# Cross-attention and an FP4-rounded gated MLP: weight units regrouped, two conversion buffers added, first chunk's and last tile's order changed

## The chip, the cores and the metric

The kernel runs on one core of a Trainium2 chip. The core's engines run their own instruction streams side by side and meet through semaphores: TensorE (PE in the profile, its weight loads apart as PEld), VectorE (DVE), ScalarE (ACT), GpSimd (POOL) and SyncE (SP), which issues most of the transfers. The metric is the device time of one execution in microseconds, median over the runs; lower is better.

## The reference, cut to what matters

```python
x = x + tanh(g_xattn) * attention(layernorm(x), ctx, ctx)   # x (2, 2048, 512), ctx (2, 128, 256), 16 heads of 32
x = x + tanh(g_ffn) * ffn(layernorm(x))

def fp4_quant_dequant(x):          # blocks of 16 along the last dimension
    scale = max(max(abs(block)) / 6, 1e-12)
    return GRID[searchsorted(MID, abs(block / scale))] * sign(block) * scale

def ffn(x):                        # w_gate, w_up: 1408 x 512, w_down: 512 x 1408 as used
    h = silu(fp4_linear(x, w_gate)) * fp4_linear(x, w_up)
    return fp4_linear(h, w_down)   # fp4_linear rounds both of its operands to the FP4 grid
```

Both weights and activations of the gated MLP are rounded to a grid of eight magnitudes per block of 16. So the kernel has to round three weight matrices once, and the activations of each token tile.

## The kernel before, in words

Every product is made of float16 pieces: a float32 operand is split into a high part (a float16 copy, made by ScalarE) and a low part (the float32 value less the high one, made by POOL or VectorE).

The program has two parts. **Part 1** goes over the 4096 tokens in eight *chunks* of 512 (`body(i)`, i = 0 to 7; each engine has a program of its own with a function of that name, so the order of work on an engine is written out by hand and every meeting of two engines is a semaphore). In a chunk TensorE transposes the normalised rows of the next chunk, makes its q (`q_product`, 64 products), makes scores for the row maxima (`max_scores`, sixteen steps of four products, each read by VectorE's `maximum`, L1154), scores for the exponentials, the sums with v (`attend`), and the output projection. POOL computes the layer norm's statistics (`norm_stats`), VectorE normalises (`normalise`, L1141) and makes the low parts of the transposed rows (`x_low`, L1135). The q rows of a chunk are *stacked*: DMAs copy the high part, the low part and the high part again into three groups of 32 partitions of `qs`, so that one product of 98 rows makes a score. For chunk 0 that is done by twelve row DMAs in the first chunk's prologue (SyncE's `stack_rows`, L269, eight of them; ScalarE issues the four for the low part).

Between these steps the weights of the MLP are rounded, in 34 *units* of 128 rows: 22 for gate and up (512 wide), then 12 for down (512 or 384 wide, written `w_unit<-in_L_ffn_w_down_dram` in transfers). `UNITS_OF` says how many units each chunk takes. In its chunk a unit is loaded by SyncE (`load_unit`, L290) into one of six buffers (`w_unit`, the unit's slot), multiplied by the reciprocal scales on POOL (`unit_scaled`, L497), given its magnitude by ScalarE (`unit_magnitude`), rounded by two instructions of VectorE (`unit_rounded`, L1221 and L1223) and multiplied by the scale on POOL (`unit_back`, L502). In the next chunk it is split into high and low parts (`unit_high`, `unit_low`) and transposed by a DMA (`cross_unit`, L303). A gate or up unit lands in the table of weights that the MLP uses. A down unit lands in its own, now free, `w_unit` buffer, and is then stored to memory (`store_unit`, L309), from where part 2 reads it. `exchange(i)` issues these transfers in SyncE's queue, in the order crossing, store, load:

```python
                        if 2 <= n < len(out_) + 2 and n - 2 < len(in_) and out_[n - 2].down:
                            sp.wait_ge(w_st[n - 2], 16 * stores(out_[n - 2]))
                            load_unit(in_[n - 2])
```

The prologue also finds the block maxima of the gate matrix (`gate_maxima(0, 5)`, L1227), scale factors for the other weight matrices (a chain of small instructions up to L1405, on which ScalarE's high part of the output projection, `woh`, waits at L1004) and the low part of the q weights (`wql`, L1383, two halves).

**Part 2** (the function `ffn`) takes 32 *tiles* of 128 tokens. Each goes through normalising, rounding, gate and up products (L1769), the hidden activation in three column groups c = 0, 1, 2 (512, 512, 384 wide), their rounding, and the down products (L1815). VectorE finds a group's block maxima (`hidden`), scales it (`h_scaled`: `hs` L1930, the reciprocal `hrc`, and `h` times `hrc`, L1937), and rounds it (`h_rounded`, L1947 and L1950) after ScalarE has put the magnitude into a bank. `row_scale` (L1956 to L1967) finds one scale per row; with its result `hsn` POOL multiplies the groups back (L1727). ScalarE and POOL split them into high and low parts, SyncE transposes them (L1690), and TensorE makes the down products, which VectorE adds to the residual `yr` (L1973); SyncE stores it. In the last tile nothing of a next tile lies behind this chain.

## Time and profile before

| | |
|---|---|
| median of 3 runs | 1060.67 us (1060.37 to 1061.9) |
| the profiled execution | 1059.13 us |
| its span (first to last instruction) | 1057.3 us |
| granted TensorE clock, mean over the span | 0.995 of full speed |
| busy: PE | 1030.3 us (97%), 6416 instructions |
| busy: PEld (weight loads, beside PE) | 515.4 us (49%) |
| busy: DVE | 916.4 us (87%), 1958 instructions |
| busy: ACT | 454.5 us (43%), 754 instructions |
| busy: POOL | 537.2 us (51%), 587 instructions |
| share of the chain that ended last | PE 75%, DVE 10%, POOL 5%, issue 4%, ACT 3%, DMA 2% |

The first feed-forward tile's work stands near 374 us of the span, ahead of it the eight chunks. A share of busy time is a mean over stages with different limits, so it says which engine to look at and not what an edit in one stage is worth. Times in the rows below are counted from the span's start.

### The profile page before, as it was taken

To read this page: it belongs to the slowest core of one execution; us is meant where nothing else is said; L and a number is where in the kernel's file an instruction comes from. 1 tells how busy PE (TensorE), PEld (TensorE's weight loads), DVE (VectorE), ACT (ScalarE), POOL (GpSimd) and SP (SyncE) were. 2 spreads that over 40 slices of the span, in tenths; PEclk is the share of its full clock that TensorE was granted. 3 is DMA by queue.
4 is the path that set the end of the run, shared out by engine and by line. 5 is a ranking of instruction groups with operands and counts; after the bars stand their busy time and mean duration, and the time that the engine had idled before them with its cause. 6 is when DMAs were issued, how large, how long until landed. Compare 5 with 4: busy or idle time off the path is not lost.

```text
span 1057.3 us, 18548 instructions
## 1 busy us (share of the span) xinstructions
PE 1030.3 (97%) x6416; PEld 515.4 (49%) x6416; DVE 916.4 (87%) x1958; ACT 454.5 (43%) x754; POOL 537.2 (51%) x587
## 2 busy tenths in 40 slices
PE   6899999999999999999999999999999999999998
PEld 4445545545455544444444444444444444444443
DVE  6789999898897589999998999889998999899974
ACT  4764665766665533333333333333333333333331
POOL 5466487696585144454445444544354434543442
PEclk8999999999999999999999999999999999999999
DMA  8757777877787733333323333333324233423232
GB/s 300 214 157 261 183 190 172 196 200 183 191 207 165 227 87 79 86 90 81 96 68 91 81 78 86 85 87 76 88 77 94 67 97 77 92 70 97 57 79 74
DMA packets 229404, 131.77 MB, mean 125 GB/s; under 512 B 179037, under 2 KB 196201, under 8 KB 229098
## 3 DMA queue, kind: packets, MB, share of 16 engines
q1 hardware_dynamic: 225106, 124.56, 46.6%
q10 hardware_dynamic: 4248, 6.56, 1.9%
q8 instruction: 29, 0.48, 0.2%
q14 instruction: 21, 0.17, 0.1%
HBM read 57.42 MB, written 19.66 MB: 73 GB/s over the span
## 4 chain that ended last, share of the span: by engine, by line
PE 75%; DVE 10%; POOL 5%; issue 4%; ACT 3%; DMA 2%; ACTq 1%; SPq 0%; POOLq 0%; DVEq 0%
PE bank L1769 37%; PE bank L1815 19%; PE bank L670 5%; PE bank L752 5%; PE bank L780 2%; PE bank L703 2%; PE bank L786 2%; PE bank L766 2%; DVE nm L1154 1%; POOL ohl L472 1%; DMA xc<-in_x_dram 1%; ACT probs_out L1076 1%; POOL h L1727 1%; DVE st L1123 1%; PE bank L648 1%
## 5 line engine op out<-in xcount | busy, mean ns | idle before, releaser
L1769 PE MATMUL bank<-gate_up,qf 128*128 128x512 f16 (+1 forms) x2304 | 463.9, 361 | 0.0
L1769 PEld LDWEIGHTS bank<-gate_up,qf 128*128 128x128 f16 x2304 | 224.7, 98 | 231.2 <-issue 0.4
L1815 PE MATMUL bank<-down_w,h_across 128*128 128x512 f16 x1056 | 233.1, 379 | 2.2 <-DMA h_across<-h_parts 1.4
L1727 POOL TENSOR_TENSOR h<-h,hsn 128x512 f32<-128x512 f32 (+1 forms) x96 | 93.2, 985 | 139.8 <-DVE hsn L1967 139.8
L1815 PEld LDWEIGHTS bank<-down_w,h_across 128*128 128x128 f16 x1056 | 103.1, 98 | 124.0 <-DVE yr L1973 1.8
L1868 ACT ACTIVATE bank<-h 128x512 f32<-128x512 f32 (+1 forms) x96 | 54.3, 565 | 232.0 <-DVE h L1937 228.1
L1735 POOL TENSOR_TENSOR h_parts<-h,h_parts 128x512 f16<-128x512 f32 (+1 forms) x96 | 101.8, 1074 | 0.0
L1859 ACT CAST h_parts<-h 128x512 f16<-128x512 f32 (+1 forms) x96 | 55.9, 583 | 101.4 <-POOL h L1727 101.4
L1154 DVE TENSOR_REDUCE nm<-bank 128x4 f32<-128x512 f32 x128 | 82.6, 685 | 9.7 <-PE bank L703 9.4
L1550 POOL TENSOR_TENSOR xc<-xc,xs 128x512 f32<-128x512 f32 x32 | 33.9, 1058 | 109.9 <-DVE xc L1545 109.9
L1917 DVE TENSOR_TENSOR h<-sg,bank 128x512 f32<-128x512 f32 (+1 forms) x96 | 61.1, 636 | 26.8 <-ACT sg L1848 26.8
L752 PE MATMUL bank<-woh,ohl 128*128 128x512 f16 x256 | 82.5, 379 | 0.0
L1076 ACT ACTIVATE probs_out<-bank,small 128x512 f32<-128x512 f32 x128 | 76.8, 694 | 7.6 <-PE bank L766 7.5
L1848 ACT ACTIVATE sg<-bank,w_powers 128x512 f32<-128x512 f32 (+1 forms) x96 | 61.9, 645 | 41.8 <-PE bank L1769 41.7
L1503 POOL TENSOR_TENSOR f_lt<-f_lt,w_powers 128x1 f32<-128x1 f32 x32 | 17.3, 541 | 100.2 <-DVE f_lt L1497 100.2
L1937 DVE TENSOR_TENSOR h<-h,hrc 128x512 f32<-128x512 f32 (+1 forms) x96 | 64.0, 666 | 3.3
L1950 DVE SCALAR_TENSOR_TENSOR h<-bank,h 128x512 f32<-128x512 f32 (+1 forms) x96 | 62.1, 647 | 3.3
L1920 DVE TENSOR_REDUCE ham<-h 128x32 f32<-128x512 f32 (+1 forms) x96 | 61.6, 642 | 3.3
L1947 DVE SCALAR_TENSOR_TENSOR h<-bank,h 128x512 f32<-128x512 f32 (+1 forms) x96 | 61.3, 639 | 3.0 <-ACT bank L1868 3.0
L703 PE MATMUL bank<-ks,qs 98*128 98x128 f16 x512 | 49.9, 221 | 2.8 <-issue 2.2
L1566 POOL TENSOR_TENSOR xhl<-xc,xhl 128x512 f16<-128x512 f32 x32 | 37.0, 1157 | 25.7 <-ACT xhl L1559 25.7
L703 PEld LDWEIGHTS bank<-ks,qs 98*128 98x128 f16 x512 | 37.7, 98 | 25.3 <-issue 3.6
(205 smaller groups left out, 1589.4 us busy)
## 6 DMA issues: line engine op xcount, KB each, us to landing
qs<-qh SPq DMA_DIRECT2D x64, 128.0 KB
xr<-in_x_dram SPq DMA_DIRECT2D x16, 512.0 KB, 4.3
x_after_attention<-xr SPq DMA_DIRECT2D x32, 256.0 KB, 3.0
xc<-x_after_attention SPq DMA_DIRECT2D x32, 256.0 KB, 3.0
yr<-x_after_attention SPq DMA_DIRECT2D x32, 256.0 KB, 3.0
out_dram<-yr SPq DMA_DIRECT2D x32, 256.0 KB, 2.0
xc<-in_x_dram SPq DMA_DIRECT2D x6, 1024.0 KB, 5.2
qs<-ql SPq DMA_DIRECT2D x28, 128.0 KB
```

The source lines that it names most:

```text
L703: m = mm(max_bank(i, n)[:, g * LKV:(g + 1) * LKV], qs[p][0:ROWS, h, t * P:(t + 1) * P], ks[0:ROWS, h, p, :], start=g == 0, stop=True, skip ...
L752: m = mm(bank[t % 2][:], a[:, kt, t * P:(t + 1) * P], w[:, kt, :], start=False, stop=n == 3 * KT - 1)
L1076: a.activation(pr[:, n % 8, :], bank[2 + n % 4][:], ACT.Exp, scale=cexp).then_inc(s["exp_ok"], 1)
L1154: d.tensor_reduce(nm[:, t, hg * G:(hg + 1) * G], max_bank(i, n)[:].rearrange("p (g k) -> p g k", g=G), AX.X, ALU.max, negate=True).then_in ...
L1727: g.tensor_tensor(blocks(hb[p][:, a:b]), blocks(hb[p][:, a:b]), per_block(hsn[:, a // BLK:b // BLK], WIDE[c] // BLK), ALU.mult).then_inc(s ...
L1735: g.tensor_tensor(low, hb[p][:, a:b], high, ALU.subtract).then_inc(s["hl_ok"], 1)
L1769: m = nc.tensor.matmul(bank[banks_of(i, c)[half]][:, 0:WIDE[c]], xt[:, a, :], w[:, kt, col:col + WIDE[c]], start=k == 0, stop=k == 3 * KT - 1)
L1815: m = mm(out_bank(i)[:], across(ft, h, i), w[:, ft, :], start=ft == 0 and n == 0, stop=ft == FT - 1 and n == 2)
L1848: nc.scalar.activation(sg[c % 2][:, 0:WIDE[c]], bank[banks_of(i, c)[0]][:, 0:WIDE[c]], ACT.Silu, scale=cgu).then_inc(s["sg_ok"], 1)
L1920: d.tensor_reduce(ham[:, a // BLK:b // BLK], blocks(hb[p][:, a:b]), AX.X, ALU.max, apply_absolute_value=True).then_inc(s["hred"], 1)
L1937: d.tensor_tensor(blocks(hb[p][:, a:b]), blocks(hb[p][:, a:b]), per_block(hrc[:, ba:bb], bb - ba), ALU.mult).then_inc(s["ha_ok"], 1)
L1950: d.scalar_tensor_tensor(hb[p][:, a:b], hm[:, 0:WIDE[c]], GRID_MIN, hb[p][:, a:b], ALU.max, ALU.subtract).then_inc(s["hq_ok"], 1)
```

## The change

- `UNITS_OF` gives chunk 1 six units instead of five, and chunk 6 four instead of five.
- The four down units u22, u23, u26 and u27 (two of chunk 4, two of chunk 5) cross into two buffers of their own (`down_across`, in a part of `w_maxima` that is not used then) instead of their `w_unit` buffer. The load of the next unit into that `w_unit` buffer follows the crossing at once, without the wait for the store. Units 26 and 27 wait for the stores of 22 and 23, whose place they take.
- Chunk 0's q rows are stacked in two halves, heads 0 to 7 and heads 8 to 15, so 24 row DMAs instead of twelve: twenty on SyncE, four on ScalarE. The first eight `max_scores` of chunk 0 take the first half's heads for all four token tiles, the others the second half's.
- Chunk 1's normalisation goes from ScalarE to VectorE. With `gate_maxima(0, 5)`, which stood behind the factor chain, it goes ahead of `x_low(1)`. POOL computes its statistics after two low parts of q instead of before them.
- On TensorE in chunk 0 v's product goes ahead of the transposes; eight q products of chunk 1 stand ahead of the scores instead of sixteen, and two behind each score instead of one and a half. ScalarE's first q tile of chunk 1 and `v_scaled(0)` come right behind `woh`.
- The gate matrix is loaded in two pieces (5 and 6 row tiles); `bo_sel` and the zero rows get another place in memory.
- In chunks with fewer than six units the order of the units around the output rows is adapted (`here[2:min(4, len(here) - 1)]`), and in the last chunk the split of its first units (one instead of two ahead of the first low part).
- In the last tile `row_scale` goes between the scale and the reciprocal of group c = 2.

```diff
-    UNITS_OF = (0, 5, 6, 6, 6, 6, 5, 0)
+    UNITS_OF = (0, 6, 6, 6, 6, 6, 4, 0)
...
+        PAD = 1024 - 2 * FT * XB
+        am_all = sb("w_maxima", [P, PAD + 2 * FT * XB + KT * FB], f32, ph)
+        am = am_all[:, PAD:]
+        down_across = [am_all[:, 512 * n:512 * n + 512].bitcast(f16) for n in range(2)]
...
-        zero = aux[64:66, :].bitcast(f16)
+        zero = aux[96:98, :].bitcast(f16)
+        bo_sel = aux[:, 192:256].bitcast(bf16)
...
+        def stacked(i):
+            return STACK * (i // 2 + 1) - (16 if i % 2 == 0 else 0)
...
+        scratch = {units[4][4].u: 0, units[4][5].u: 1, units[5][2].u: 0, units[5][3].u: 1}
...
+        def token_and_heads(i, n):
+            return divmod(n, HG) if i >= 1 else (n % TC, n // TC)
...
+                def landed(w):
+                    if w.u in scratch:
+                        return down_across[scratch[w.u]][:, 0:2 * w.width]
+                    return raw[w.slot][:].bitcast(f16)[:, 0:2 * w.width]
...
+                    if w in units[5][2:4]:
+                        earlier = units[4][w.slot + 2]
+                        sp.wait_ge(w_st[earlier.slot], 16 * stores(earlier))
...
-                            if not out_[n].down and n < len(in_):
+                            if (not out_[n].down or out_[n].u in scratch) and n < len(in_):
...
-                        if 2 <= n < len(out_) + 2 and n - 2 < len(in_) and out_[n - 2].down:
+                        if 2 <= n and n - 2 < len(in_) and out_[n - 2].down and out_[n - 2].u not in scratch:
...
-                stack_zero(0)
+                stack_zero(0, qs_half)
+                def stack_half(a, r, src):
+                    for g in range(G):
+                        h = g + G * 2 * a
+                        sp.dma_start(qs[0][DK * r:DK * r + DK, h:h + G + 1:G, :],
+                                     src[DK * g:DK * g + DK, 2 * a:2 * a + 2, :]).then_inc((qs_half, qs_dma[0])[a], 16)
+                sp.wait_ge(s["qh_ok"], 2)
+                stack_half(0, 0, qh)
+                sp.wait_ge(s["ql_ok"], 2)
+                stack_half(0, 1, ql)
+                stack_half(0, 2, qh)
                 sp.wait_ge(s["qh_ok"], KT)
-                stack_rows(0, 0, qh)
-                stack_rows(0, 2, qh)
+                stack_half(1, 0, qh)
+                stack_half(1, 2, qh)
...
-                norm_stats(1)
                 q_low(0, 0)
                 q_low(0, 1)
+                norm_stats(1)
...
+                    if i == 0 and n == 8:
+                        pe.wait_ge(qs_dma[0], stacked(0))
...
+                            v_product(0)
                         transposes(i + 1)
                         if i == 0:
-                            v_product(0)
                             maxima_across(3, bank[7], mx[:, 5:8])
                             pe.wait_ge(s["qf_ok"], KT)
                             q_product(1, 0, 4)
                             maxima_everywhere(3, bank[7], 3)
-                            q_product(1, 4, 16)
+                            q_product(1, 4, 8)
...
+                    if i >= 1:
+                        pe.wait_ge(qs_dma[i % 2], stacked(i))
+                    else:
+                        pe.wait_ge(qs_half, STACK)
...
-                            if i >= 1:
-                                q_product(i + 1, 16 + n * 2, 18 + n * 2)
-                            else:
-                                q_product(1, 16 + 3 * n // 2, 16 + 3 * (n + 1) // 2)
+                            first = 16 if i >= 1 else 8
+                            q_product(i + 1, first + n * 2, first + n * 2 + 2)
...
-                act.dma_start(gu_raw[:, 0, :, :], w_gate.rearrange("(t p) n -> p t n", p=P)).then_inc(ld_raw[0], 16)
+                for t0, t1, done in ((0, 5, ld_raw[0]), (5, FT, gate_late)):
+                    act.dma_start(gu_raw[:, 0, t0:t1, :], w_gate.rearrange("(t p) n -> p t n", p=P)[:, t0:t1, :]
+                                  ).then_inc(done, 16)
...
-                                act.dma_start(qs[0][DK:2 * DK, g:H:G, :], ql[DK * g:DK * g + DK, :, :]).then_inc(qs_dma[0], 16)
...
+                            q_out(1, 0)
+                            v_scaled(0)
...
-                    if mt == 1:
-                        normalised(1)
...
+                    if i == 1:
+                        dve.wait_ge(s["xt_ps"], KT)
                     for t in range(TC):
-                        d.tensor_scalar(xc[:, t, :], xc[:, t, :], rstd[:, t:t + 1], shift[:, t:t + 1],
+                        d.tensor_scalar(xc[:, t, :], (x_next if i == 1 else xc)[:, t, :], rstd[:, t:t + 1], shift[:, t:t + 1],
...
-                        for w in here[2:4]:
+                        for w in here[2:min(4, len(here) - 1)]:
...
+                normalise(1)
+                gate_maxima(0, 5)
...
-    def h_scaled(dve, j, p, i, c):
+    def h_scaled(dve, j, p, i, c, scales_first=None):
...
+        if scales_first is not None:
+            scales_first(j, p, i)
...
-            h_scaled(dve, j, p, i, 2)
-            row_scale(j, p, i)
+            h_scaled(dve, j, p, i, 2, row_scale if i == last else None)
+            if i < last:
+                row_scale(j, p, i)
             h_rounded(j, p, 2)
```

Three places show how instructions move. First VectorE's program in the prologue, behind the first half of `wql`; `probs_out` is where chunk 1's raw rows lie, `small` holds statistics and factors, `aux` and `bank` the maxima across partitions. Before:

```order
L1123 BN_STATS st<-probs_out 128x6 x4
L1130 BN_AGGR lt<-st 128x2 x4
L1383 SCALAR_TENSOR_TENSOR wql<-qs,small,wqh 128x4x256
L1392 TENSOR_REDUCE small<-xr 128x1
L1394 TENSOR_REDUCE small<-qs 128x1
L1135 TENSOR_TENSOR xtl<-bank,xth 128x512 x4
L1190 TENSOR_REDUCE aux<-bank 3x1
```

Farther down, the last steps of the factor chain stand ahead of the gate maxima and the sixteen row maxima (`nm`):

```order
L1402 TENSOR_SCALAR small<-small 128x1
L1403 TENSOR_SCALAR small<-small 128x1
L1405 TENSOR_SCALAR small<-small,w_powers 128x1
L1227 TENSOR_REDUCE w_maxima<-gate_up 128x5x32
L1154 TENSOR_REDUCE nm<-bank 128x4 x16
```

After, from the same instruction on:

```order
L1156 BN_STATS st<-probs_out 128x6 x4
L1163 BN_AGGR lt<-st 128x2 x4
L1418 SCALAR_TENSOR_TENSOR wql<-qs,small,wqh 128x4x256
L1427 TENSOR_REDUCE small<-xr 128x1
L1429 TENSOR_REDUCE small<-qs 128x1
L1176 TENSOR_SCALAR xc<-probs_out,small 128x512 x4
L1262 TENSOR_REDUCE w_maxima<-gate_up 128x5x32
L1168 TENSOR_TENSOR xtl<-bank,xth 128x512 x4
L1225 TENSOR_REDUCE aux<-bank 3x1
```

The four `xc` instructions (the normalisation of chunk 1) are new on this engine, and the gate maxima have moved up from behind the factor chain; both now stand ahead of the second `xtl` group and of the chain.

Second SyncE's queue, in the exchange that loads chunk 6's units while chunk 5's cross and are stored; `w_parts`, `bv_b` and `xhl` are the three places of split units. Before, from the third crossing to the fourth of five loads:

```order
L303 DMA_TRANSPOSE w_unit<-xhl 128x8x128
L309 DMA w_down_split<-w_unit 128x3x128 x2
L290 DMA w_unit<-in_L_ffn_w_down_dram 128x512
L303 DMA_TRANSPOSE w_unit<-w_parts 128x8x128
L309 DMA w_down_split<-w_unit 128x4x128 x2
L290 DMA w_unit<-in_L_ffn_w_down_dram 128x384
L303 DMA_TRANSPOSE w_unit<-bv_b 128x6x128
L309 DMA w_down_split<-w_unit 128x4x128 x2
L290 DMA w_unit<-in_L_ffn_w_down_dram 128x512
L303 DMA_TRANSPOSE w_unit<-xhl 128x8x128
L309 DMA w_down_split<-w_unit 128x3x128 x2
L290 DMA w_unit<-in_L_ffn_w_down_dram 128x512
```

After, from the second crossing to the last load, four of them:

```order
L323 DMA_TRANSPOSE w_unit<-xhl 128x8x128
L329 DMA w_down_split<-w_unit 128x3x128 x2
L323 DMA_TRANSPOSE w_maxima<-w_parts 128x8x128
L301 DMA w_unit<-in_L_ffn_w_down_dram 128x512
L329 DMA w_down_split<-w_unit 128x4x128 x2
L301 DMA w_unit<-in_L_ffn_w_down_dram 128x384
L323 DMA_TRANSPOSE w_maxima<-bv_b 128x6x128
L301 DMA w_unit<-in_L_ffn_w_down_dram 128x384
L329 DMA w_down_split<-w_maxima 128x4x128 x2
L301 DMA w_unit<-in_L_ffn_w_down_dram 128x512
L323 DMA_TRANSPOSE w_unit<-xhl 128x8x128
```

Before, each load stands behind the store of the unit whose buffer it takes. After, the third and the fourth load follow their crossings into `w_maxima` directly.

Third VectorE's program in the last tile, from the third group's maxima on. Before:

```order
L1920 TENSOR_REDUCE ham<-h 128x24
L1930 TENSOR_SCALAR hs<-ham,w_powers 128x24
L1933 RECIPROCAL hrc<-hs 128x24
L1935 TENSOR_SCALAR hrc<-hrc 128x24
L1937 TENSOR_TENSOR h<-h,hrc 128x384
L1956 TENSOR_REDUCE hrow<-hs 128x1
L1958 TENSOR_SCALAR hrow<-hrow 128x1
L1961 RECIPROCAL hrow<-hrow 128x1
L1965 TENSOR_SCALAR f_fac<-hrow,w_powers 128x1
L1967 TENSOR_SCALAR hsn<-hs,hrow 128x88
L1947 SCALAR_TENSOR_TENSOR h<-bank,h 128x384
L1950 SCALAR_TENSOR_TENSOR h<-bank,h 128x384
```

After:

```order
L1956 TENSOR_REDUCE ham<-h 128x24
L1966 TENSOR_SCALAR hs<-ham,w_powers 128x24
L1994 TENSOR_REDUCE hrow<-hs 128x1
L1996 TENSOR_SCALAR hrow<-hrow 128x1
L1999 RECIPROCAL hrow<-hrow 128x1
L2003 TENSOR_SCALAR f_fac<-hrow,w_powers 128x1
L2005 TENSOR_SCALAR hsn<-hs,hrow 128x88
L1971 RECIPROCAL hrc<-hs 128x24
L1973 TENSOR_SCALAR hrc<-hrc 128x24
L1975 TENSOR_TENSOR h<-h,hrc 128x384
L1985 SCALAR_TENSOR_TENSOR h<-bank,h 128x384
L1988 SCALAR_TENSOR_TENSOR h<-bank,h 128x384
```

The five instructions from `hrow` to `hsn` have moved ahead of the two on `hrc` and the multiplication of `h`; the two roundings stay last.

## Rows read from the trace of the kernel before

**Rows 1.** Windows by chunk: us, busy us (instructions), clock, DMA share, GB/s.

```profile
76.39:118.91 42.52, 40.69 (x384) 22.11 (x381) 39.96 (x75) 23.50 (x39) 21.65 (x23) 1.00 0.68 213
...
201.26:241.52 40.26, 40.06 (x378) 21.83 (x378) 35.86 (x62) 26.98 (x46) 30.10 (x31) 1.00 0.79 197
241.52:283.47 41.95, 40.33 (x377) 21.81 (x378) 36.52 (x62) 26.88 (x46) 29.63 (x31) 1.00 0.76 192
283.47:326.01 42.54, 41.48 (x378) 22.36 (x377) 33.48 (x55) 28.86 (x50) 30.23 (x31) 1.00 0.87 205
```

**Rows 2.** VectorE's timeline, first chunk: start, us, instruction, count, [idle before <-releaser].

```profile
21.22 2.59 DVE L1383 SCALAR_TENSOR_TENSOR wql<-qs,small,wqh 128x1024 f16<-128x1024 f32 x1 [0.70 <-ACT wqh L925]
...
28.79 1.25 DVE L1383 SCALAR_TENSOR_TENSOR wql<-qs,small,wqh 128x1024 f16<-128x1024 f32 x1
...
37.97 2.48 DVE L1135 TENSOR_TENSOR xtl<-bank,xth 128x512 f16<-128x512 f32 x4 [4.61 <-ACT xth L912]
...
43.62 2.81 DVE L1227 TENSOR_REDUCE w_maxima<-gate_up 128x160 f32<-128x2560 f32 x1
...
52.29 6.07 DVE L1154 TENSOR_REDUCE nm<-bank 128x4 f32<-128x512 f32 x10 [0.76 <-PE bank L703]
```

**Rows 3.** Timeline of the other engines and SyncE's queue, first chunk.

```profile
31.79 2.28 POOL L468 TENSOR_TENSOR ql<-qf,qh 128x512 f16<-128x512 f32 x2
...
36.83 6.00 SPq L269 DMA_DIRECT2D qs<-qh  x8
...
44.19 2.00 ACT L1004 ACTIVATE woh<-qs,small 128x2048 f16<-128x2048 f32 x1 [4.80 <-DVE small L1405]
...
46.41 0.38 PE L703 MATMUL bank<-ks,qs 98*128 98x128 f16 x4 [2.22 <-issue]
...
52.71 0.79 ACT L954 ACTIVATE qf<-bank,small 128x512 f32<-128x512 f32 x1
```

**Rows 4.** Timeline of VectorE, chunk 1, one of a unit's two rounding instructions.

```profile
110.01 0.68 DVE L1221 SCALAR_TENSOR_TENSOR w_unit<-bank,w_unit 128x512 f32<-128x512 f32 x1
```

**Rows 5.** Timeline of VectorE and POOL, ends of chunks 1 and 5.

```profile
116.88 1.92 DVE L1141 TENSOR_SCALAR xc<-xc,small 128x512 f32<-128x512 f32 x4
...
271.05 1.06 POOL L497 TENSOR_TENSOR w_unit<-w_unit,w_recip 128x512 f32<-128x512 f32 x1 [3.99 <-DMA w_unit<-in_L_ffn_w_down_dram]
...
274.07 6.07 POOL L502 TENSOR_TENSOR w_unit<-w_unit,w_negscale 128x512 f32<-128x512 f32 x6
...
277.26 3.62 DVE L1141 TENSOR_SCALAR xc<-xc,small 128x512 f32<-128x512 f32 x4
```

**Rows 6.** Timeline of SyncE's queue and of ScalarE, chunk 6.

```profile
307.91 0.37 SPq L290 DMA_DIRECT2D w_unit<-in_L_ffn_w_down_dram  x1
...
317.89 0.60 ACT L1537 ACTIVATE bank<-xc 128x512 f32<-128x512 f32 x1 [2.19 <-POOL xc L1530]
```

**Rows 7.** Timeline of the last feed-forward tile's end, all engines.

```profile
1037.96 0.24 DVE L1930 TENSOR_SCALAR hs<-ham,w_powers 128x24 f32<-128x24 f32 x1
...
1038.78 0.56 DVE L1937 TENSOR_TENSOR h<-h,hrc 128x384 f32<-128x384 f32 x1
...
1039.92 0.27 DVE L1967 TENSOR_SCALAR hsn<-hs,hrow 128x88 f32<-128x88 f32 x1
...
1040.26 2.08 POOL L1727 TENSOR_TENSOR h<-h,hsn 128x512 f32<-128x512 f32 x2 [11.36 <-DVE hsn L1967]
...
1041.16 0.74 DVE L1973 SCALAR_TENSOR_TENSOR yr<-bank,f_fac,yr 128x512 f32<-128x512 f32 x1
...
1043.54 4.47 SPq L1690 DMA_TRANSPOSE h_across<-h_parts  x3
...
1046.75 1.45 PE L1815 MATMUL bank<-down_w,h_across 128*128 128x512 f16 x6 [1.38 <-DMA h_across<-h_parts]
```

**Rows 8.** Timeline of the first feed-forward tile, VectorE and POOL.

```profile
374.34 2.27 POOL L472 TENSOR_TENSOR ohl<-probs_out,ohl 128x512 f16<-128x512 f32 x2 [2.93 <-ACT ohl L969]
...
375.56 1.46 DVE L1937 TENSOR_TENSOR h<-h,hrc 128x384 f32<-128x384 f32 x1
```

55 lines of the change are left out of this document (25 added, 30 removed).

## The prediction

> **What bounds the kernel now.** The granted clock comes first: one core, 0.995 of full speed over the span, so nothing large is lost to it. Next I cut the span into its stages with the windows view. The second part (the feed-forward tiles) is TensorE work without gaps and is not touched, except for its last tile. The first part is eight chunks of attention with the same TensorE work in each, so one chunk can be the yardstick for another: cut at the first transpose of each chunk, chunk 4 takes 40.26 us with TensorE busy for 40.06 of them, while chunk 1 takes 42.52, chunk 5 41.95 and chunk 6 42.54 [rows 1]. So TensorE is the bound, and what an edit can win is what a chunk takes beyond 40.26: 1.69 us in chunk 5 and 2.28 in chunk 6. It can lose most where VectorE is nearly full too: 39.96 busy of 42.52 us in chunk 1 [rows 1]. Then I read the timeline of each such place, engine by engine, for the wait that ends last there: in the first chunk VectorE's sixteen row maxima, which start behind the first four scores at 46.8, after a wait of TensorE for the stacked q rows [rows 3], and end at 58.36 [rows 2]; in chunk 5 a late weight unit on POOL [rows 5]; in chunk 6 the same, passed on to ScalarE [rows 6]; at the end the wait for the last tile's transposes [rows 7].
>
> **The change part by part.**
>
> *First chunk, about -1.6 us.* The score products start at 46.41 after 2.22 us of waiting [rows 3], when the rows have landed. Eight row DMAs hold SyncE's queue for 6.00 us, 0.75 each [rows 3]. Now 20 of half the size are issued there, from about 29.6 us on, when the first two q tiles exist. If a half costs 0.75 as well (upper end), the twelve that the first eight products need are out at about 38.6, the other eight at 44.6; at half the price 34 and 39. Either is early enough for 46.4, so this wait is gone. What is late next is VectorE. Its order gets two things ahead of the second chunk's low parts (L1135): the normalisation of chunk 1, four instructions that ScalarE did before, and the gate maxima of 2.81 us that stood behind them [rows 2]. The maxima only change place; the normalisation is new work, 1.92 us when POOL is idle and 3.62 when POOL works beside it (the same instruction in chunks 1 and 5 [rows 5]). And it starts late: two POOL subtractions of 1.14 us stand ahead of the statistics now, which were done at 31.8 [rows 3]; that makes some 33.9. Another effect delays it as well. The instruction L1383 takes 1.25 us alone and 2.59 when it meets work of POOL [rows 2]; the first subtraction now begins at about 28.6, just before it, so I charge 0.8 us to it and to all behind it on VectorE. So the normalisation runs from 34.1 to 36.7 (one collision) or 37.7 (two), the gate maxima to 39.4 or 40.4, the low parts 2.48 more, to 41.9 or 42.9; they ended at 40.45 [rows 2]. From their end to the end of the factors' chain it is 3.2 us (40.45 to 43.62, where the gate maxima stood [rows 2]), so the maxima start at 45.1 to 46.2 instead of 46.8. ScalarE's woh starts at the same moment; it was 44.19 and q tile 1 was out 9.31 us later, at 53.50 [rows 3]. The new ScalarE order has the same instructions in between, so q tile 1 comes at 54.4 to 55.5. TensorE now issues two q products per score instead of one and a half, and its 37th, ahead of the last score, needs that tile. From there two products, four score products and one maximum of 0.6 us end the phase 1.6 to 1.7 us later, at 56.0 to 57.2 instead of 58.36. That is -1.2 to -2.4; I take -1.6. Bounds: -0.5 if both collisions and a slower TensorE come together, -2.95 if nothing collides.
>
> *Chunk 1, +1.45 us.* It rounds six units instead of five. Two VectorE instructions of 0.68 each per unit are 1.3 us [rows 4], the wider scale tables some 0.15. The new one stands between the third and the fourth output row, on an engine that has no gap from there to the chunk's end, and the first attention product also waits for it; so nothing hides it. Bounds +0.6 (VectorE's 2.56 idle us of this chunk [rows 1] take half) and +1.9 (ScalarE's exponentials queue behind the new unit's magnitude too). Chunks 2 to 4 have six units before and after.
>
> *Chunk 5, -1.65 us.* POOL waited 3.99 us for the sixth unit, whose load is held back until an earlier unit has been stored from the same buffer [rows 5]. Its six multiplications by the scale then ran from 274.07 to 280.14, over the normalisation, which took 3.62 instead of 1.92 us and held TensorE. With buffers of their own for the two down units, all six loads go out as in chunk 4, so I expect chunk 4's time: 41.95 - 40.26 = 1.69. Bounds -0.8, -1.7.
>
> *Chunk 6, -2.0 us.* The last of five loads is issued at 307.91, and behind it ScalarE waits 2.19 us on POOL, with the exponentials queued behind it [rows 6]. There are four units now and their loads go out by about 300 us, while POOL is still busy with earlier work; the wait of 2.19 goes, less a little for the tile's own scaling on POOL. Bounds -0.8, -2.28. The last chunk has one unit less to convert; ScalarE and POOL have room there, so nothing.
>
> *Last tile, +1.0 us.* The row scale goes ahead of the last three instructions of the third hidden group. The scales are there at 1038.20 and hsn at 1040.19 [rows 7]; the row scale takes 0.93 of this, so hsn would come at 1039.16, and POOL starts 1.03 earlier. TensorE waits 1.38 at this place [rows 7], so it looks like -1.03. But the three instructions now run while POOL does its two multiplications, 1039.23 to 1041.31. In the first feed-forward tile the same L1937 met POOL: it took 1.46 us and ended at 377.02, 0.41 behind POOL's 376.61 [rows 8]; alone it takes 0.56 [rows 7]. So here it ends at 1041.72 instead of 1039.34. ScalarE takes the magnitude behind it, VectorE rounds, and then adds yr: in the trace 2.56 us from the end of L1937 to the end of L1973 at 1041.90 [rows 7], now 1044.28. SyncE stores that tile, 0.37 us for the issue [rows 6], before it issues the transposes: 1044.65 instead of 1043.54 [rows 7]. TensorE's last products start 1.0 us later. Without the collision, hsn gains but the store of yr still comes later by 0.9, at 1043.2: -0.3. Those are the two ends, -0.3 and +1.1; I take +1.0, as the rows show the collision each time that such a pair meets.
>
> A rule stands against two of the edits here. The Trainium skill, "SBUF — State Buffer", section "Who interferes with whom", says that a VectorE instruction with two SBUF inputs, or in a two-port mode, and a GpSimd instruction lock each other out for a whole instruction, whoever starts first. The trace agrees (2.59 against 1.25 us [rows 2]). By the rule the last tile loses; by the bare durations it wins 0.3.
>
> *Nothing:* the zero rows and bo's selection only change their place in memory; the gate load in two halves has landed long before 36 us, as the whole of it is waited for by nobody; v's product changes place with the transposes on TensorE.
>
> **Sum.** -1.6 + 1.45 - 1.65 - 2.0 + 1.0 = -2.8 us. The profiled execution took 1059.13 (its span of 1057.3 and 1.83 around it), so it would take 1056.3. The median of the runs is 1.54 higher, 1060.67, and I predict against that: 1057.9 us. Changes below 0.2%, 2.1 us, can hardly be told from none in this kernel.
>
> **The rivals.**
> *Nothing collides.* Then the first chunk gives -2.95 and the last tile -0.3: -2.95 + 1.45 - 1.65 - 2.0 - 0.3 = -5.45, 1055.2 us. For it: the collisions depend on who is first by some tenths. Against: each overlap of such a pair in the rows is long [rows 2, 5, 8].
> *The sixth unit costs twice.* Chunk 2 has one more low part on POOL (1.1 us), which pushes its scale multiplications towards the normalisation there; chunk 5 shows the price, up to 1.7. With +1.9 in chunk 1 and +1.3 in chunk 2 the sum is -1.05: 1059.6, no measurable change. For it: chunk 1 and chunk 2 are full on VectorE. Against: chunk 4 with six low parts takes 40.26.
> *The halves come late, slower.* The second half's rows are issued among the next x chunk and the up load of 2.9 MB. The ninth score needs them at about 49. Each us after that is a us lost; from 52 on the gain is gone, and at 55 the time is 1064. Before, the last rows took 3.6 us from the last issue to the products' start, so 44.6 + 3.6 = 48.2 even at the full issue price; that speaks against it.
> *The change doesn't do what it says:* the loads of chunk 6's first two units still wait for a store. But in the trace the first two loads were never late, so this costs nothing.
>
> **How the numbers follow.** Forecast 0.55 (1056.5 to 1059.2 by its own bounds), nothing collides 0.15, sixth unit twice 0.24, late halves 0.06. Faster than 1058.55: three quarters of the forecast, all of the second, a little of the third: 0.62. Slower than 1062.8: 0.06. The rest 0.32. The range reaches from the second case to the third, 1055.0 to 1060.0, and leaves out less than 2 in 10.
>
> **What would show it.** First chunk: no wait ahead of the first score, L1383 at about 2 us, maxima from 45 to 56.5 us, TensorE waiting for q tile 1 near the end. Chunk 1 at about 44 us, chunk 5 near 40.3, chunk 6 near 40.6. In the last tile L1937's counterpart at well over 1 us and TensorE's last wait near 2.4 us. I am wrong if chunk 1 stays at 42.5, if chunk 5 or 6 does not shrink, or if the last wait gets shorter.

## The result: slower, where 2.8 us less was forecast

| | median, us | range, us | runs |
|---|---|---|---|
| kernel before | 1060.52 | 1059.72 to 1061.9 | 4 |
| changed kernel | 1067.8 | 1064.01 to 1069.83 | 4 |
| changed kernel, measured again (before 1060.69) | 1065.0 | 1061.47 to 1067.2 | 6 |

The ratio to the kernel before is 1.0068 (1.0052 to 1.0084), and 1.0045 (1.003 to 1.006) the second time; by the medians that is 7.3 us more, and 4.3 the second time. The forecast was 1057.9 with a range of 1055.0 to 1060.0. The spread is wider as well. The profiled execution of the changed kernel is its fastest of the first four: 1064.01, a span of 1062.2 us.

Below are the windows of the changed kernel, cut at the first transposes as in [rows 1]: chunks 1, 2, 4, 5 and 6.

```profile
76.18:120.04 43.86, 41.05 (x383) 21.97 (x380) 41.31 (x77) 23.90 (x40) 23.71 (x25) 1.00 0.67 212
120.04:161.29 41.25, 40.69 (x381) 21.67 (x377) 37.60 (x63) 26.89 (x46) 30.08 (x31) 1.00 0.74 184
203.50:244.60 41.10, 40.65 (x380) 21.66 (x377) 35.83 (x62) 26.89 (x46) 30.04 (x31) 1.00 0.75 189
244.60:284.49 39.89, 39.88 (x381) 21.85 (x377) 34.87 (x62) 26.85 (x46) 29.27 (x31) 1.00 0.87 205
284.49:325.18 40.69, 40.68 (x381) 22.33 (x377) 30.54 (x53) 27.51 (x48) 27.74 (x28) 1.00 0.82 198
```

And chunk 2 of the kernel before, which was not shown:

```profile
118.84:158.99 40.15, 40.07 (x381) 21.74 (x377) 37.59 (x63) 26.36 (x45) 28.94 (x30) 1.00 0.73 192
```

The chunks did much of what was forecast. Against [rows 1], chunk 1 takes 43.86 instead of 42.52 us, chunk 5 39.89 instead of 41.95, chunk 6 40.69 instead of 42.54. Chunk 2 has lost 1.1.

The rest is found by comparing the start of each TensorE product with the start of the same product before. The difference runs as follows: -0.2 us behind the first chunk; +2.3 behind chunk 2; +3.15 behind chunk 4; -0.8 at the end of chunk 6; +0.4 at the first feed-forward tile; +1.85 at the last chunk's scores; unchanged through 31 tiles; +3.2 at the last products' start; and +4.9 at their end. So chunks 1, 2 and 4 lose 3.35 us, and chunks 5 and 6 win nearly 4. The first chunk wins 0.2 us in this execution where 1.6 were forecast, and three places behind chunk 6 lose 5.7 us together. These four places follow.

The first place is the **first chunk**. Here is TensorE's timeline there, in the changed kernel:

```profile
40.95 0.39 PE L702 MATMUL bank<-xtl,wqh 128*128 128x512 f16 x1 [1.36 <-DVE xtl L1168]
...
43.19 0.38 PE L654 MATMUL bank<-aux 3*128 3x3 f32 x2 [1.41 <-DVE aux L1226]
...
44.96 0.63 PE L737 MATMUL bank<-ks,qs 98*128 98x128 f16 x4
...
56.59 0.39 PE L702 MATMUL bank<-xth,wqh 128*128 128x512 f16 x1 [0.94 <-ACT qf L987]
```

ScalarE and its DMA issues (ACTq), and SyncE's row issues:

```profile
42.04 0.60 ACTq L1036 DMA_DIRECT2D gate_up<-in_L_ffn_w_up_dram  x1
45.47 2.00 ACT L1039 ACTIVATE woh<-qs,small 128x2048 f16<-128x2048 f32 x1 [5.43 <-DVE small L1442]
49.26 0.78 ACT L985 ACTIVATE qh<-bank,small 128x512 f16<-128x512 f32 x1 [1.79 <-DMA qs<-qh]
```

```profile
34.73 8.23 SPq L412 DMA_DIRECT2D qs<-qh  x12
```

The scores start at 44.96 without a wait for rows, instead of 46.41 [rows 3], and woh at 45.47, as forecast. Then ScalarE's first q tile of chunk 1, which overwrites `qh`, waits 1.79 us for the last row transfers. They were issued by 42.96 and are there at 49.2, 6.2 us later; before, it was 3.6 [rows 3].

The second and third places are at the **start of the last chunk**:

```profile
328.53 1.02 PE L1805 MATMUL bank<-gate_up,qf 128*128 128x512 f16 x4 [1.30 <-DMA qf<-xhl]
...
342.11 0.81 SPq L1710 DMA_DIRECT2D down_w<-w_down_split  x2
...
345.77 0.51 ACTq L1095 DMA_DIRECT2D qs<-nl  x1
...
352.55 1.04 PE L800 MATMUL bank<-qs,ks 98*128 98x512 f16 x4 [1.23 <-DMA qs<-nl]
```

The same transfers before:

```profile
345.33 0.51 ACTq L1060 DMA_DIRECT2D qs<-nl  x1
...
346.26 0.81 SPq L1674 DMA_DIRECT2D down_w<-w_down_split  x2
...
350.71 1.03 PE L766 MATMUL bank<-qs,ks 98*128 98x512 f16 x4
```

TensorE arrives 0.8 us early and waits 1.30 for the first feed-forward tile's transposed rows, which land at 328.29, 1.7 us later than before (326.55). Then the load of the down weights (2.9 MB) starts 4.2 us earlier, since the last down units are stored earlier. It is now ahead of the small transfer of the stacked maxima (`nl`), which lands 6.2 us after its issue instead of 1.6, so that TensorE waits 1.23 us.

The fourth place is the **last tile**:

```profile
1041.11 2.07 POOL L1763 TENSOR_TENSOR h<-h,hsn 128x512 f32<-128x512 f32 x2 [10.34 <-DVE hsn L2005]
1041.28 0.93 DVE L1973 TENSOR_SCALAR hrc<-hrc 128x24 f32<-128x24 f32 x1
1042.24 1.36 DVE L1975 TENSOR_TENSOR h<-h,hrc 128x384 f32<-128x384 f32 x1
...
1046.05 0.34 SPq L1715 DMA_DIRECT2D out_dram<-yr  x1
1046.50 4.02 SPq L1726 DMA_TRANSPOSE h_across<-h_parts  x3
...
1049.93 8.97 PE L1851 MATMUL bank<-down_w,h_across 128*128 128x512 f16 x33 [2.70 <-DMA h_across<-h_parts]
```

With the 1.86 us that the tile starts later taken off, POOL starts earlier (1041.11, that is 1039.25 against 1040.26 [rows 7]). The transposes are issued at 1044.64 against 1043.54 [rows 7], where the prediction's chain said 1044.65. TensorE's last wait is 2.70 us. Behind it the 33 products take 8.97 us. Before, the same 33 took:

```profile
1046.75 7.28 PE L1815 MATMUL bank<-down_w,h_across 128*128 128x512 f16 x33 [1.38 <-DMA h_across<-h_parts]
```

The window of the slow stretch in the changed kernel (columns as in [rows 1]) shows the difference:

```profile
1050.90:1054.00 3.10, 3.10 (x9) 1.18 (x8) 0.00 (x0) 0.00 (x0) 0.00 (x0) 0.50 0.44 122
```

The granted clock is 0.50, the lower of the two levels (1.2 GHz), all through these 3.1 us. The 33 products take 1.69 us more than before.

### The profile page after: what moved, and what is told of

The parts are those of the page before. It is cut to its first block, busy times and chain, and to the rows that moved or that the text cites. A ratio compares the mean times of both kernels' runs of the same rounds, so it can differ in the third digit from the quotient of the medians.

```text
span 1062.2 us, 18564 instructions
## 1 busy us (share of the span) xinstructions
PE 1032.1 (97%) x6416; PEld 515.0 (48%) x6416; DVE 916.7 (86%) x1962; ACT 451.3 (42%) x750; POOL 537.1 (51%) x587
## 4 chain that ended last, share of the span: by engine, by line
PE 76%; DVE 8%; DMA 5%; POOL 3%; SPq 3%; ACT 3%; issue 1%; ACTq 0%; DVEq 0%; POOLq 0%
PE bank L1805 42%; PE bank L1851 22%; PE bank L786 3%; PE bank L814 2%; PE bank L702 2%; PE bank L820 2%; PE bank L800 2%; DVE nm L1189 2%; SPq L412 1%; DMA qs<-nl 1%; POOL ohl L504 1%; DMA gate_up<-bv_b 1%; DMA xc<-in_x_dram 1%; DVE w_unit L1256 1%; SPq L280 1%
```

## The experiments

Ratios are to runs of the kernel before on the same chip, with their intervals; a difference in us is worked out from the ratio, unless medians are named. Where a kernel leaves parts out, it leaves out parts of the change, not of the computation. The one that adds work nobody reads says so.

### Undoing one part of the changed kernel

**The changed kernel once more.** 

> The changed kernel itself, once more. Its four times spread from 1064.0 to 1069.8 us, those of the kernel before from 1059.7 to 1061.9, and the trace at hand is of the fastest. Theory (fixed losses): the losses seen in that trace (first feed-forward tile's transposes +1.05, stacked maxima of the last chunk +1.4, last tile +3.0) are in every execution, and the rest of the spread is something else, so a second trace shows the same places within 0.5 us each. Rival (chance meetings): transfers that meet by chance decide, and a second trace loses its time in other places, or at the same places by more than 1 us more or less.

Its trace has the same waits: 1.36 and 1.41 in the first chunk, 1.51 and 0.75 in the last, 2.69 in the last tile. But the last products ran at full clock:

```profile
1049.09 7.28 PE L1851 MATMUL bank<-down_w,h_across 128*128 128x512 f16 x33 [2.69 <-DMA h_across<-h_parts]
```

So the waits are in both traces, within the 0.5 us of the theory, and the fall of the clock behind the last of them is not. The profiled execution, 1061.47, is the fastest of its six.

**The last tile as before.**

```diff
-            h_scaled(dve, j, p, i, 2, row_scale if i == last else None)
-            if i < last:
-                row_scale(j, p, i)
+            h_scaled(dve, j, p, i, 2)
+            row_scale(j, p, i)
```

> The changed kernel with the last tile's order as before. Theory (in that place VectorE and POOL meet, +1.3, and TensorE's clock falls behind the longer wait, +1.7): 3.0 us less than the changed kernel on the same chip, TensorE's last wait back at 1.4 us and no slow products behind it. Rival (the meeting alone, as predicted, the clock's fall being chance): 1.0 to 1.3 us less. Rival (the order is a gain of 0.3 as bare durations have it): the same time or 0.3 more.

1.0044 (1.0027 to 1.006), 1064.19 us. The last wait is 1.37 and the products take 7.28, as the theory said of the place. The median is only 0.8 below the changed kernel's and the ratio the same as its second one (1.0045), nearest to the rival that expected no difference; with these spreads (6 and 7 runs, 6 us wide) it tells little. The traced execution lost its time elsewhere: TensorE waited 1.81 us for the first feed-forward tile's transposes, and the clock was 0.50 for 6.8 us from there on. The run of this part alone, below, tells more.

**The old shares of units.**

```diff
-    UNITS_OF = (0, 6, 6, 6, 6, 6, 4, 0)
+    UNITS_OF = (0, 5, 6, 6, 6, 6, 5, 0)
...
-                        sp.wait_ge(w_st[earlier.slot], 16 * stores(earlier))
+                        if earlier.down:
+                            sp.wait_ge(w_st[earlier.slot], 16 * stores(earlier))
```

> The changed kernel with the old shares of units, 5, 6, 6, 6, 6, 5. One crossing buffer then takes a down unit of chunk 4 and both take units of chunk 5. Theory (the sixth unit is paid in chunk 1 and again in chunk 2): chunk 1 takes 42.5 instead of 43.9 us and chunk 2 40.2 instead of 41.3, -2.6 together, and chunk 6 gives some of it back (+0.5 to +1.5): 1 to 2 us less than the changed kernel. Rival (the unit costs nothing net, the extra time of chunk 2 is a late transfer): -1.4 in chunk 1, +1.4 in chunk 6, no difference.

1.0023 (1.0011 to 1.0035), 1062.87 us, by the medians 2.1 less than the changed kernel. Its windows of chunks 1, 2 and 5:

```profile
78.52:120.96 42.44, 40.62 (x384) 22.02 (x380) 39.88 (x75) 23.50 (x39) 21.65 (x23) 1.00 0.68 213
120.96:161.10 40.14, 40.13 (x380) 21.66 (x376) 37.58 (x63) 26.35 (x45) 28.95 (x30) 1.00 0.74 190
...
244.81:284.68 39.87, 39.87 (x380) 21.83 (x376) 34.95 (x62) 26.81 (x46) 29.25 (x31) 1.00 0.83 199
```

The sixth unit costs 1.4 us in chunk 1 and 1.1 in chunk 2. Chunk 5's gain stays, so it comes from the buffers. The load of the down weights starts at 348.74 here, behind the stacked maxima again, and TensorE waits neither for them nor for the first feed-forward tile's rows: the second and the third place go with the shares, as the run of the shares alone has both waits (0.95 and 0.97 us).

**The load of the down weights behind two stores.**

```diff
+                        store(i - 1, 0)
+                        store(i - 1, 1)
                         for w in every:
                             if w.down:
                                 sp.wait_ge(w_st[w.slot], 16 * stores(w))
                         rows.load_down(sp)
-                        store(i - 1, 0)
-                        store(i - 1, 1)
```

> The changed kernel with the load of the down weights (2.9 MB) issued behind the first two stores of the last chunk instead of ahead of them, so behind the stacked maxima (qs<-nl) as in the kernel before. Theory (the earlier load holds up the small transfer that TensorE waits for): TensorE's wait of 1.23 us ahead of the last chunk's scores goes, 1.2 us or more less, and if this meeting is also what spreads the times, the slow executions of 1067 to 1070 us go with it. Rival (the small transfer was late by chance): wait and time as in the changed kernel.

1.0032 (1.0019 to 1.0046), 1063.42 us, by the medians 1.6 less. The intervals overlap, so the time alone does not settle it, but the wait is gone, and the maxima land 1.6 us after their issue again:

```profile
346.45 0.51 ACTq L1095 DMA_DIRECT2D qs<-nl  x1
...
350.77 0.82 SPq L1710 DMA_DIRECT2D down_w<-w_down_split  x2
...
351.83 1.03 PE L800 MATMUL bank<-qs,ks 98*128 98x512 f16 x4
```

The times still reach 1068.5, so this meeting is not what spreads them. In this trace too the clock falls to 0.50 at the last tile's wait (2.73 us), and the 33 products take 8.77 us.

### One part alone, on the kernel before

**The first chunk's edits alone.** All other parts of the diff are taken back, except for the new places in memory.

> The kernel before with the first chunk's edits alone (q rows in halves, the normalisation on VectorE, the other order of maxima and products, the gate load in two pieces). The prediction's step says -1.6 us. Theory from the traces of the changed kernel: from the first transpose to the exponentials it takes 44.7 instead of 45.4, so -0.7 where TensorE's clock stays up, and new short waits of TensorE (1.4 and 1.4 us near 40 and 42, up to 1.7 near 55) after which the clock falls for about 3 us in some executions: median between -0.5 and +1.5 and a wider spread than the kernel before. Rival (the step as predicted): -1.2 to -2.4, the spread of the kernel before.

1.0017 (1.0006 to 1.0028). The step that was to win 1.6 us loses 1.8, more than either expectation. The up load, ScalarE's q tile and the last twelve row issues here:

```profile
41.01 0.60 ACTq L1037 DMA_DIRECT2D gate_up<-in_L_ffn_w_up_dram  x1
49.51 0.78 ACT L986 ACTIVATE qh<-bank,small 128x512 f16<-128x512 f32 x1 [3.24 <-DMA qs<-qh]
```

```profile
33.92 8.67 SPq L413 DMA_DIRECT2D qs<-qh  x12
```

**The buffers alone** (`down_across` for one unit of chunk 4 and the third and fourth of chunk 5; old shares).

> The kernel before with the crossing buffers alone, for one down unit of chunk 4 and two of chunk 5, and the old shares of units. Theory: chunk 5 takes 39.9 instead of 41.95 us (-2.07, as with the changed kernel under either share of units), but chunk 6 starts earlier and its five units and the first feed-forward tile's transposes do not: TensorE waits in chunk 6 or ahead of the first tile for 1.3 to 2 us, and the net is -0.7 to 0. Rival (what is won in chunk 5 stays): -2.0.

0.9989 (0.9978 to 0.9999), -1.2 us. Its chunk 5 took 39.88. The middle lies between the two expectations, and the interval (-2.3 to -0.1 us) reaches both. In the trace TensorE waits 0.97 us in chunk 6, and not for the first feed-forward tile's rows.

**The last tile's order alone.**

> The kernel before with the last tile's order of the changed kernel alone. The prediction's step says +1.0 (bounds -0.3 and +1.1). Theory from the traces: TensorE's last wait is 2.7 instead of 1.4 us in every execution, +1.3, and in about half of them the clock falls behind it, +1.6 more: +1.3 to +3, median near +2. Rival (the wait alone): +1.0 to +1.4 with the spread of the kernel before.

1.0023 (1.0013 to 1.0033), +2.4 us (1.4 to 3.5), inside the theory's range and above the rival's. The last wait is 2.73, and in the traced execution the clock stayed up.

**Buffers, and the first feed-forward tile's transposes one store earlier.**

```diff
                     residual(i, 0)
+                    if i == last - 1:
+                        tiles.transposed(sp, 0, i - last + 1, i - last + 1)
                     if i >= 1:
                         store(i - 1, 3)
-                    if i >= last - 1:
+                    if i == last:
                         tiles.transposed(sp, 0, i - last + 1, i - last + 1)
```

> The crossing buffers alone, and SyncE issues the transposes of the first feed-forward tile's rows one store earlier in its queue. Theory (what chunk 5 wins is given back at this transfer, whose issue is tied to SyncE's queue): the wait ahead of the first tile's products goes, and 0.5 to 1.5 us less than with the buffers alone. Rival (its issue waits for POOL's low part, not for the queue): no difference to the buffers alone.

0.9988 (0.9979 to 0.9998): no difference to the buffers alone, as the rival had it. With the buffers alone TensorE did not wait at that tile, so there was nothing to win; the rival's reason is not shown by this.

### What costs in the first chunk and the last tile

**ScalarE's order put back.**

```diff
-                            q_out(1, 0)
-                            v_scaled(0)
                             act.wait_ge(s["wsplit_h"], 3)
...
                             a.copy(bo_hi, bo_b).then_inc(s["bo_ok"], 1)
+                            q_out(1, 0)
+                            v_scaled(0)
```

> The first chunk's edits alone, as in the run before, but ScalarE's first q tile of chunk 1 stands behind the work on the output projection again, as in the kernel before. Theory (that tile overwrites the q rows, so ScalarE waits 1.8 to 3.2 us for the last stacking transfers, with the output projection's work queued behind it, and TensorE then waits 1.7 us for the second q tile): the second q tile comes some 2 us earlier, that wait of TensorE near 57 us goes, and the time is 0.5 to 1.7 us less than with the first chunk's edits alone. Rival (TensorE is held by VectorE's row maxima there): no difference.

1.0016 (1.0002 to 1.0029): the wait near 57 us went, and the time did not change. The theory failed as stated. So this wait by itself does not account for the loss. In the traced execution the clock was 0.50 for 6.8 us of this chunk from 43.1 us on, where it was 3.4 with the edits alone; whether that takes the gain in every execution is not known.

**Chunk 1's normalisation back on ScalarE, its statistics first on POOL.**

> The first chunk's edits alone, with chunk 1's normalisation on ScalarE and its statistics ahead on POOL, as in the kernel before; all else stays. Theory (the normalisation on VectorE, 3.4 us, is what delays the low parts and the factor chain): TensorE's waits of 1.36 and 1.41 us near 40 and 42 us shrink below 1 us, woh starts 1 to 2 us earlier, but ScalarE still waits for the stacking transfers: 0.3 to 1.2 us less than with the first chunk's edits alone. Rival (ScalarE is as full as VectorE and the q tiles come later by its 2.9 us): no difference or slower.

1.0047 (1.003 to 1.0064), 3 us worse than the edits alone. TensorE's scores now wait for the rows themselves:

```profile
51.90 0.61 PE L738 MATMUL bank<-ks,qs 98*128 98x128 f16 x4 [4.01 <-DMA qs<-qh]
```

Those rows were issued by 44.64, 2.0 us later than with the edits alone, and landed 7.2 us after that. Late rows cost here directly, on TensorE. As two things were moved back at once, this does not show which of them was needed.

**Eleven idle products ahead of the last wait**, with the last tile's order alone:

```diff
+        pe.wait_ge(s["h_ok"], count(NT // 2 - 1, 1, NC, 1))
+        for n in range(11):
+            mm(bank[banks_of(last, 0)[0]][:], across(n, 0, last - 1), dnh[:, n, :], start=True, stop=True)
         down(NT // 2 - 1, 1, last)
```

> The kernel before with the last tile's order of the changed kernel alone, and eleven products of TensorE that nobody reads (into a bank that is free, of the tile before) ahead of its last wait, 2.4 us of the 2.7. Theory (the last tile costs 1.3 by a later transfer and up to 1.6 more by the clock that falls behind the wait): no slow product behind the wait in the trace, median +1.2 to +1.5 against the kernel before, about 1 us less than without these products. Rival (the clock falls for another reason): the same time as without them, +2.4.

1.0015 (1.0004 to 1.0027), +1.6 us, where the order alone gave +2.4. The wait left is 0.37 us:

```profile
1045.48 2.54 PE L1842 MATMUL bank<-down_w,h_across 128*128 128x512 f16 x11
...
1048.39 7.28 PE L1815 MATMUL bank<-down_w,h_across 128*128 128x512 f16 x33 [0.37 <-DMA h_across<-h_parts]
```

The intervals overlap, so the clock's share of 0.8 us is a guess that the time does not settle.

**Buffers for the fourth and fifth unit of chunk 5**, with the earlier transposes.

```diff
-        scratch = {units[4][5].u: 1, units[5][2].u: 0, units[5][3].u: 1}
+        scratch = {units[4][5].u: 1, units[5][3].u: 0, units[5][4].u: 1}
...
-                    if w is units[5][3]:
+                    if w is units[5][4]:
```

> The crossing buffers alone with the old shares of units, given to the fourth and fifth unit of chunk 5 instead of the third and fourth, and the first feed-forward tile's transposes issued one store earlier. Theory (chunk 6's wait of 0.9 us is its fifth unit, whose load stands behind the last store): this wait goes and the time is 0.5 to 1.3 us less than with the buffers on the third and fourth, 1.8 to 3 us less than before. Rival (chunk 6 waits for the third unit then, or its wait is another one): no difference.

0.9979 (0.9964 to 0.9993), -2.2 us; the wait in chunk 6 is gone. In its place TensorE, now earlier, waits 1.55 us for the first feed-forward tile's rows in the traced execution, although their transposes are issued one store earlier.

**The up load behind woh.**

```diff
-                            act.dma_start(gu_raw[:, 1, :, :], w_up.rearrange("(t p) n -> p t n", p=P)
-                                          ).then_inc(ld_raw[1], 16)
                             act.wait_ge(s["fac_ok"], 4)
                             a.activation(woh[:], wo_raw, ACT.Copy, scale=cwo).then_inc(s["wsplit_h"], 1)
+                            act.dma_start(gu_raw[:, 1, :, :], w_up.rearrange("(t p) n -> p t n", p=P)
+                                          ).then_inc(ld_raw[1], 16)
```

> The first chunk's edits alone, and ScalarE issues the load of the up weights (2.9 MB) behind woh instead of ahead of it. Theory (this load starts at 41 to 42 us, beside the last stacking transfers, which then land 6 to 7 us after their issue instead of 3.6): the rows land near 46.5, ScalarE's wait for them (3.2 us in the run of these edits alone) is below 1 us, TensorE's wait near 57 us goes, 0.5 to 1.5 us less than the first chunk's edits alone. Rival (they land late since there are twice as many): wait and time as before.

0.9989 (0.9981 to 0.9998): from +1.8 to -1.2 us by the place of one issue, more than the theory had. ScalarE and SyncE there:

```profile
45.28 0.38 ACTq L1039 DMA_DIRECT2D gate_up<-in_L_ffn_w_up_dram  x1
47.18 0.76 ACT L986 ACTIVATE qh<-bank,small 128x512 f16<-128x512 f32 x1
```

```profile
35.02 8.36 SPq L413 DMA_DIRECT2D qs<-qh  x12
```

The rows are issued by 43.38, no earlier than in the changed kernel, and the q tile at 47.18 waits for nothing: 3.8 us at most. By the time of their semaphore in the traces, the last of them is in at 44.81, 1.4 us after the issue; with the edits alone it was 49.41, 6.8 us after. From the first transpose to the first exponential this chunk takes 43.76 us, against 45.39 before and 46.49 with the edits alone. Windows of the kernel before, of the edits alone and of this kernel:

```profile
18.75:64.14 45.39, 40.48 (x216) 21.48 (x215) 35.79 (x69) 29.24 (x42) 22.36 (x32) 0.90 0.74 222
```

```profile
17.69:64.18 46.49, 40.12 (x216) 21.12 (x215) 39.95 (x73) 26.80 (x39) 22.11 (x32) 0.93 0.75 223
```

```profile
18.07:61.83 43.76, 39.30 (x215) 20.85 (x215) 36.74 (x69) 27.26 (x40) 21.71 (x32) 0.93 0.79 233
```

**The gate maxima behind the factor chain, and both.**

> The first chunk's edits alone, but the gate maxima (2.8 us) stand behind the factor chain again; the normalisation stays on VectorE. Theory (TensorE's waits of 1.4 and 1.4 us near 40 and 42 us, and woh's late start, come from the 6.2 us that stand ahead of the low parts on VectorE, and the clock falls behind them): these waits go or are below 0.8 us, woh starts 2 us earlier; but the row maxima then start behind the gate maxima as in the kernel before: 0 to 1.5 us less than the first chunk's edits alone. Rival (only the stacking transfers hold the chunk): no difference.

1.002 (1.0008 to 1.0032): no difference to the edits alone, as the rival had it.

> Both of the former: gate maxima behind the factor chain and the up load behind woh. Theory (late low parts and late rows are two separate losses of the first chunk's edits): 1 to 2.5 us less than these edits alone, so the time of the kernel before or up to 0.7 less. Rival (one of them alone decides): as the better one of the two.

0.9985 (0.9976 to 0.9994): as the better one. So the loss goes with the late rows, and the gate maxima add nothing that these runs can tell.

Part of it is the clock. In all seven traces with the first chunk of before, and in all nine with the new one, whole or varied, and the up load ahead of woh, the granted clock falls to 0.50 at least once between 40 and 60 us, for 3.4 us or more. In none of the four with the up load behind woh (the two runs above that have it, and the two kernels below) does it fall there. Why it does not is open: TensorE's two waits of 1.4 us near 41 and 43 us are still in two of these four traces.

**The new shares alone.**

> The kernel before with the new shares of units alone, 6, 6, 6, 6, 6, 4, every down unit in its own buffer as before. Theory: chunk 1 takes 43.9 (+1.4), chunk 2 41.1 (+1.0), chunk 5 stays at 42, chunk 6 wins up to 2 us and gives half of it back at the first feed-forward tile's transposes and behind the earlier load of the down weights: +0.5 to +2 against the kernel before. Rival (chunk 6 pays for chunks 1 and 2): no difference.

1.0042 (1.0023 to 1.006), +4.5 us, more than either expectation. Its chunks 1, 2 and 5:

```profile
74.94:118.81 43.87, 41.05 (x384) 21.98 (x380) 41.32 (x77) 23.87 (x40) 23.68 (x25) 1.00 0.69 212
118.81:160.16 41.35, 40.69 (x381) 21.66 (x377) 37.60 (x63) 26.87 (x46) 30.05 (x31) 1.00 0.76 183
...
244.72:288.90 44.18, 42.20 (x381) 22.60 (x377) 34.97 (x62) 26.87 (x46) 29.26 (x31) 0.96 0.77 187
```

Without the buffers chunk 5 takes 44.18 instead of 41.95. Of these 2.2 us, 1.9 are TensorE's busy time (42.20 against 40.33): the clock falls to 0.50 for 3.4 us there. ScalarE waits 4.3 instead of 2.4 us for a unit from POOL ahead of that; it fits that two down units of chunk 4 are stored ahead of the loads, where before it was one, but no run separates the two. The shares cost time without the buffers, and with them too, by the run with the old shares (2.1 us by the medians, though the intervals overlap); the buffers do not need the shares.

### The account, and a better kernel

**The changed kernel mended** in three places (up load, down weights' load, last tile).

> The changed kernel with three places mended and all else kept, its shares of units too: the up load behind woh, the load of the down weights behind the first stores of the last chunk, the last tile's order as before. Theory (the account of the single runs adds up): the up load gives back 2.9, the last tile 2.4 to 3, the down weights' load 1 to 1.6 of the changed kernel's loss of 5 to 7, so it lies within 1.5 us of the kernel before, and what stays is the sixth unit in chunks 1 and 2 against the buffers' gain. Rival (the losses are one loss, given back once): 2 to 4 us slower than the kernel before.

0.9987 (0.9973 to 1.0001), 1058.53 us against 1060.77: 1.4 us less by the ratio, 2.2 by the medians, and the interval reaches 1. So the loss of 4 to 7 us is gone with these three places, and they account for the missed sign.

**What won, together.**

> What won, together: the first chunk's edits with the up load behind woh and the gate maxima behind the factor chain, the crossing buffers for the fourth and fifth unit of chunk 5 with the old shares, the first feed-forward tile's transposes one store earlier, the last tile as before. Theory (the gains add, -1.6 and -2.2): 3 to 4 us less than the kernel before. Rival (what is won ahead is lost at the first feed-forward tile's transposes): 1.5 to 2.5 less.

1055.35 us (1054.44 to 1057.1) against 1060.77: 0.9951 (0.9933 to 0.9969), faster than both kernels. It is 5.2 us less than before, in the middle more than the expected 3 to 4, but the interval (3.3 to 7.1) holds the sum of the gains. TensorE's wait at the first feed-forward tile is 0.59 us there.

## Why the prediction was wrong, step by step

- **First chunk, -1.6: wrong in sign, +1.8 alone.** The start of the scores, woh's start, the maxima from 45.63 us on and the wait for q tile 1 came as written. The step that failed is "the new ScalarE order has the same instructions in between": it also has a wait, since that tile overwrites the rows that are being stacked. ScalarE waited 1.79 us (3.24 with the edits alone), and q tile 1 was out at 56.54 where woh's start and the 9.31 us of before give 54.78. The late-halves rival, given 0.06, named the cause, the rows among the up load, but not the path: TensorE's ninth score did not wait. Its test (rows issued by 44.6 and landing 3.6 us later) took the landing time of before as given. They were issued by 42.96, and landing took 6.2 to 6.8 us. With the up load issued later the step measures -1.2 us, inside its bounds. That the up load costs is shown; how the late rows come to 1.8 us is not, as the run without ScalarE's wait had the same time. The clock was no term of the step, and it falls less with the up load late. The Trainium skill, "DMA: Bandwidth & Descriptors", section "Issuing engines are not separate DMA queues", says that transfers started by different engines run on the same 16 DMA engines and interleave. The trace agrees: beside ScalarE's load SyncE's rows landed 6.8 us after their last issue, without it 1.4.
- **Chunk 1, +1.45:** 43.86 against 42.52, +1.34, as forecast.
- **Chunk 2, nothing:** it lost 1.1 us. The forecast said that chunk 2 has six units before and after, which holds for the rounding; it now converts six instead of five. Here the second rival (0.24) was right in place and nearly in size: the sixth unit is paid again where it is converted, as one more low part ahead of POOL's scale multiplications. Its path was another: the normalisation takes 2.26 us in both traces, and it is ScalarE that waits for the first scaled unit, 3.42 instead of 2.32 us.
- **Chunk 5, -1.65, and chunk 6, -2.0:** 39.89 (-2.06, a little more than its bound) and 40.69 (-1.85). The mechanism was right: POOL's wait of 3.99 us and ScalarE's of 2.19 are gone, and chunk 5's normalisation takes 1.91 us. What was not asked is what the earlier TensorE meets next: transposed rows that land 1.7 us later (a wait of 1.30 us) and a load of 2.9 MB that starts 4.2 us earlier (a wait of 1.23). The prediction wrote "nothing" for the last chunk.
- **Last tile, +1.0:** the meeting of VectorE and POOL came as written (0.93 and 1.36 us for instructions of 0.18 and 0.56), and the products started 1.3 later. The term was mis-sized: alone it costs 2.4 (1.4 to 3.5). What the forecast left out is the 1.2 GHz that may follow the longer wait. Of the five traces with this wait, two have slow products behind it (33 in 8.97 and 8.77 us) and three have none (7.28). A wait of 2.22 us stood in [rows 3], and slow products (0.63 instead of 0.38 us) follow it in that trace.
- **Chunk 4, no term:** 41.10 instead of 40.26, because ScalarE waits 3.31 instead of 1.92 us for a unit's crossing. No one part of the change decides it: of all 20 traces here 11 show 41.0 us or more in this chunk, with and without the buffers or shares, and 9 show 40.2 to 40.3. But the three with nothing changed ahead of the last tile are all among the 9. What decides it stays open.

As an estimate, added up with the runs of one part where there are any and else with the trace, the terms are +1.8, +1.34, +1.1, -2.06 and -1.85 for the chunks, +1.27 and +1.4 at the two places of the last chunk, and +2.4 for the last tile: +5.4 us, between the +4.3 and +7.3 of the medians; chunk 4's 0.84 of this trace is left out.

The wider spread is in part the clock: over the ten runs of the changed kernel the mean granted clock is 0.990 to 0.995; the two at 0.995 took 1061.5 and 1062.3 us, the two at 0.990 both 1067.2. Which waits make it fall in which execution is not settled.

## What to carry to other kernels

Before an issue is moved earlier, list the large transfers near it: a small transfer that an engine waits for was late twice here beside a 2.9 MB load that started sooner, by 0.8 us in one place and 4.2 in the other. When a stage gets shorter, follow the freed engine to its next meeting and price that. And price a wait of TensorE with the slow products that may follow it.

## What the runs showed of the hardware

- One DMA issue moved by some 4 us (the up load, 41.0 to 45.3) changed the kernel by 3.0 us: the same row transfers landed 6.8 us or 1.4 us after their last issue.
- A wait of 2.7 us of TensorE in the last tile was followed by 3.1 us at the granted clock 0.50 in one execution of the changed kernel and by none in another, and by such a stretch in two of five traces; it cost 1.69 us in one of them and 1.49 in the other.
- A VectorE multiplication by a constant on 128x24 took 0.93 instead of 0.18 us when it met POOL. The Trainium skill, "SBUF — State Buffer", section "Who interferes with whom", says that a VectorE instruction in a two-port mode, which such a multiplication can enter, and one of GpSimd lock each other out for a whole instruction; POOL's first multiplication ended at 1042.17 and VectorE's at 1042.20, so the trace agrees.
